# Leaving out the last 16 of TensorE's 48 dummy tasks in a four-layer diffusion transformer kernel

## The diff under test

Stream 7 has 32 tasks and not 48. The 16 that go are the last: seven in layer 1's top-k stage, the first of them right before layer 3's value projection, two beside layer 1's MLP, and seven in layer 2. The order of all other tasks is what it was.

```diff
-WARM_N = 48
+WARM_N = 32
...
 MERGE = (
     "061760610716006006161011717016000000126720707207767101712613212001603463013021171513124031330001605016110100701061702710"
-    "221111271074013033707103170057011101101001010011100100100010112001216202701410110310707077603303071617577088701182088776"
-    "127710118868710718882681967920106941930107609909693009199703910301510111101700011011101716001107110000101072002072111260"
-    "202340201111230413010030311103501330150100010112172101021017121113403310030107510110100101010010011100000101001010010100"
-    "11111111110111"
+    "221111271074013033707103170057011101101001010011100100100010112001216202701410110310707077603303071617577088701182088761"
+    "210118868101888268196920106941930106099096930091990391030151011110100011011101160011011000010102002021112602023402011112"
+    "3041301003031110350133015010001011212101021011211134033100301051011010010101001001110000010100101001010011111111110111"
 )
```

## What the kernel has to compute

```python
# layers 0 to 2, each with its own masks, biases and modulation from silu(cond)
x = x + gate * (self_attention(modulate(ln(x))) @ w_so)        # 16 heads of 16
x = x + gate * (cross_attention(modulate(ln(x)), ctx) @ w_co)  # 77 context tokens
x = x + gate * mlp(modulate(ln(x)))                            # gelu, swiglu, gelu
# layer 1's cross attention keeps the 16 largest scores of each row
top_s, top_i = jax.lax.top_k(scores, 16)
attn = jax.nn.softmax(top_s, axis=-1)
# layer 3: attention to the context, then three experts and a gate
combined = jnp.concatenate([nx, evidence, anchor], axis=-1)
router_probs = jax.nn.softmax(combined @ router_W + router_b, axis=-1)
h = jax.nn.silu(jnp.einsum('btc,ecr->bter', combined, e_w1) + e_b1)
routed = jnp.sum((jnp.einsum('bter,erh->bteh', h, e_w2) + e_b2) * router_probs[..., None], axis=-2)
g = jax.nn.sigmoid(jax.nn.silu(combined @ gate_w1 + gate_b1) @ gate_w2 + gate_b2)
x = x + g * (routed @ out_w + out_b)
```

## The kernel as it stood

| | |
|---|---|
| time, median of 3 runs | 290.97 us (290.53 to 311.56) |
| the profiled execution | 290.83 us, its span 287.9 us |
| spans of the 8 cores | 284.8 to 288.1 us |
| granted clock, mean of each core | 0.996 to 1.000 |
| TensorE, VectorE, ScalarE, GpSimd busy | 90%, 61%, 57%, 17% of the span |
| dummy matmuls (L809) | 192 instructions, 29.7 us busy |

### Its profile

One profiled execution on the slowest core, in us unless ns is written; L12 is line 12 of the kernel. 1 busy time (PEld: TensorE's weight loads), 2 busy tenths in 40 slices (PEclk: granted clock), 3 DMA queues, 4 the chain that ended last, 5 costly groups with the idle time before them and its releaser, 6 DMA issues. The chain is left out here.

```text
span 287.9 us, 6418 instructions; the slowest of 8 cores (284.8 to 288.1 us)
## 1 busy us (share of the span) xinstructions
PE 257.9 (90%) x2356; PEld 210.9 (73%) x2356; DVE 176.1 (61%) x689; ACT 164.0 (57%) x646; POOL 49.4 (17%) x82
## 2 busy tenths in 40 slices
PE   3488998998999999989998999899988898999994
PEld 2485765777789778778468889766666697898993
DVE  0387779789843457699995453477867823513415
ACT  2425768258464398558779231498767464553621
POOL 4141000000132101244455030200101120000000
PEclk9999999999999999999999999999999999999999
DMA  6799993005999293000009500810000000000001
GB/s 160 199 326 330 357 339 127 2 1 128 315 313 373 79 357 159 0 1 5 2 0 356 231 2 1 281 67 0 2 3 0 3 0 0 2 0 2 0 0 36
DMA packets 6406, 32.83 MB, mean 114 GB/s; under 512 B 1547, under 2 KB 3176, under 8 KB 4840
## 3 DMA queue, kind: packets, MB, share of 16 engines
q1 hardware_dynamic: 6088, 31.91, 32.9%
q10 hardware_dynamic: 288, 0.53, 0.8%
HBM read 32.16 MB, written 0.27 MB: 113 GB/s over the span
## 5 line engine op out<-in xcount | busy, mean ns | idle before, releaser
L1017 ACT ACTIVATE probs<-bank,nmax 128x77 f32<-128x77 f32 (+2 forms) x192 | 68.9, 402 | 20.7 <-DVE nmax L1282 9.3
L866 PE MATMUL bank<-ident,probs 128*128 128x128 f32 (+1 forms) x256 | 37.8, 278 | 3.2 <-ACT probs L1017 2.4
L602 PE MATMUL bank<-hT,w_odd 128*128 128x128 f32 x288 | 39.3, 277 | 1.3 <-ACT hT L911 1.2
L554 POOL TENSOR_TENSOR rstd<-ve,mhalf 128x1 f32<-128x1 f32 (+1 forms) x21 | 11.6, 551 | 159.8 <-DVE ve L1101 159.8
L866 PEld LDWEIGHTS bank<-ident,probs 128*128 128x128 f32 (+1 forms) x256 | 28.6, 144 | 13.5 <-ACT probs L1017 5.9
L602 PEld LDWEIGHTS bank<-hT,w_odd 128*128 128x128 f32 x288 | 35.3, 191 | 3.0 <-ACT hT L911 1.7
L1017 ACT ACTIVATION_READ_ACCUMULATOR probs<-bank,nmax 128x1 f32 x160 | 36.6, 229 | 0.0
L809 PE MATMUL bank<-ident 128*128 128x128 f32 x192 | 29.7, 288 | 1.6 <-POOL ident L535 1.5
L602 PE MATMUL bank<-hT,w_even 128*128 128x128 f32 x224 | 29.5, 286 | 1.6 <-ACT hT L911 1.1
L602 PEld LDWEIGHTS bank<-hT,w_even 128*128 128x128 f32 x224 | 27.6, 199 | 4.0 <-ACT hT L911 1.8
L809 PEld LDWEIGHTS bank<-ident 128*128 128x128 f32 x192 | 25.5, 197 | 5.8 <-issue 3.1
(11 more groups left out here) (185 smaller groups left out, 460.8 us busy)
## 6 DMA issues: line engine op xcount, KB each, us to landing
w_even<-in_w SPq DMA_DIRECT2D x1, 4096.0 KB, 15.5
w_odd<-in_w SPq DMA_DIRECT2D x1, 3072.0 KB, 23.1
w_even<-in_w3a SPq DMA_DIRECT2D x3, 1024.0 KB, 11.7
w_odd<-in_ada SPq DMA_DIRECT2D x1, 2304.0 KB, 19.8
w_more<-in_w3b SPq DMA_DIRECT2D x1, 2057.0 KB, 26.7
w_even<-in_w SPq DMA_DIRECT2D x1, 2048.0 KB, 30.9
w_odd<-in_w SPq DMA_DIRECT2D x1, 2048.0 KB, 13.1
w_more<-in_ada SPq DMA_DIRECT2D x1, 1792.0 KB, 10.3
```

Source lines behind the costliest of these rows:

```text
L554: nc.gpsimd.tensor_tensor(rstd[0:rows, k:k + 1], ve[0:rows, k:k + 1], mhalf[0:rows, :], ALU.pow).then_inc(rstd_ready, 1)
L602: last = nc.tensor.matmul(dst, x, y, start=(n == 0), stop=(n == len(pairs) - 1))
L866: last = nc.tensor.transpose(b_[0:keys, at:at + P], probs[:, score_slot(scores), src:src + keys], ident[:, :])
L1017: last = nc.scalar.activation(probs[:, r, x * width:(x + 1) * width], score_bank(t)[:, x * width:(x + 1) * width], ACT.Exp, bias=nmax[:, r ...
```

## Expected

It took VectorE as the limit in the top-k stage and TensorE back to back at two tasks on the chain. Savings of 0.9 + 0.3 = 1.2 us took 290.97 to about 289.8 us, range 288.7 to 291.9 us.

## Measured

New time over old: 1.0061, so slower.

The kernel got slower, by a little: 292.16 us, the median of 20 executions, against 290.48 us before. The ratio is 1.0061, with a 95% interval of 1.0041 to 1.0081. The profiled execution took 294.16 us, with a span of 292.4 us, so it shows the loss near its largest (the slowest of the 20 took 294.29 us).

The account below looks back on a forecast made before the run.

Parts of the forecast that it names:

- The step that failed: TensorE's clock, whole kernel: expected to hold at 1.00 without the tasks, having fallen only at the end, to 0.71.
- The estimate of the busy time: Layer 2, 210 to 220 us: without the one task there, TensorE is still about 7.3 us busy.
- way to a slower kernel: Near 217 us: clock falls once to 1.2 GHz, some 5 us of TensorE work takes 10, ending at about 295 us.
- its chances: Whole kernel's time: faster by over 2% 0.02, within 2% 0.90, slower by over 2% 0.08.
- The top-k stage: 128 to 150 us, seven tasks: VectorE is the limit, so TensorE should wait instead; 0.3 us allowed together with layer 2's attention.
- the two tasks that the chain went through: At 179.63 and 183.00 us, where TensorE runs back to back: 0.45 us each, 0.9 us saved.
- the rest: Top-k stage and the last five tasks, in layer 2's attention stages: together 0.3 us saved, an estimate.
- The places that the prediction went through: Seven tasks in the top-k stage, one after it hidden in a 0.55 us wait, two on the chain, five in layer 2's attention.

## Looking back

### Why the prediction was wrong

The main cause: without its last three dummy tasks, in layer 2's cross attention, TensorE's clock falls to 1.2 GHz on most cores somewhere between 212 and 240 us (five to seven of eight in the profiled executions of the three kernels that lacked them), which costs such a core 1.2 to 4.5 us, and the kernel's time is that of the slowest of eight cores. With only these three left out of the kernel before, the ratio was 1.0058 (1.0032 to 1.0084), against 1.0061 for all sixteen. With only these three put back into the changed kernel, it was 0.998 (0.9956 to 1.0005). The prediction said 289.8 us with a range up to 291.9 us; measured were 292.16 us against 290.48 us.

The step that failed is the clock. The prediction noticed the risk and set it aside, since the clock had fallen only at the very end, after TensorE had had no work for a while, and since it would still be busy about 7.3 us from 210 to 220 us. Both are weak reasons. The end of the kernel shows that no work at all lets the clock fall; it doesn't show that little work keeps it. The estimate of the busy time was good: over the same code TensorE was busy 7.49 us of 10 after the change, against 7.93 us before. What it doesn't support is that this holds the clock, since with the same 7.49 us one core fell and another did not. And the kernel before never ran with less than it had, so its row of full clocks couldn't say how near the edge it was. Before the fall on the changed kernel's slowest core, no gap was long: 0.87, 0.57, 0.24 and 0.53 us within about 3 us. That it is the work, and not the tasks' place and waits, was shown directly: with all sixteen tasks in place but moving 4 columns instead of 128, the clock fell too, and the ratio was 1.0101. And where a core kept its clock without the three tasks, cross attention took 13.37 us, as before the change. The Trainium skill's page "TensorE: Matmul & The Clock Gate", Part 1, says that the gate is set by how busy the array has been lately. The run with 4 columns agrees, at its ratio of 1.0101.

As its way to a slower kernel the prediction named one fall near 217 us that makes some 5 us of work take 10, and ends at 295 us. The place was about right. The size was near in part by luck: on the slowest core of the profiled execution, which took 294.16 us, two falls in layer 2 cost 2.65 + 1.42 = 4.1 us, and a third in the top-k stage, which the prediction had not thought of, 1.87 us. Its range ended at 291.9 us and left this way out, and as 295 us is still within 2% of the time before, none of its chances is that of a fall. It also thought of the fall as all or nothing. In fact every core draws for itself: in one execution core 5 kept its clock and ended after 286.2 us, and core 6 ended after 292.4 us. The median of all cores' spans rose only from 286.7 to 287.4 us, that of the slowest of eight from 288.55 to 290.2 us. The Trainium skill's page "TensorE: Matmul & The Clock Gate", Part 1, also says that the activity is watched in a rhythm that does not start with the kernel. That two cores with the same 7.49 us of work in the same stretch of code differ fits this; no run here sets the phase by itself.

The top-k stage was judged rightly as far as the gain goes. VectorE sets the pace there (busy 9.50 us of 10 from 140 to 150 us before), and on a core with a steady clock the stage's end did not move: from the kernel's second pair of transposes of xh (the normalised tokens, which TensorE turns at the head of each stage) to the pair behind the stage it took 137.06 us before (core 0) and 137.07 us after (core 5). The clock falls there as well, at 0.3 or 1.9 us inside the stage and 0.7 us right behind it. But with only the eight tasks of that part left out the kernel took 289.79 us, ratio 0.9955, so this is not what made the change slow. In the profiled execution three cores fell both inside the stage and in layer 2, and two of them, at 292.0 and 292.4 us, were by far the slowest.

The gain was sized too large as well. The prediction took 0.45 us off the path for each of the two tasks that the chain went through, 0.9 us, and 0.3 us for the rest. On the same two cores the last such transposes, at the head of layer 3, came 241.75 us behind the second pair before, and 241.47 us after the change: 0.28 us in place of 1.2 us. Where the first of the two tasks had stood, TensorE now waits 0.37 us for VectorE's normalised tokens, and the transposes behind it start no earlier: a second chain, through the residual and the normalisation, had run beside the first one and was as long. The second task gave 0.24 of its 0.45 us (3.70 us from these transposes to the scores before, 3.46 us after). The places that the prediction went through add up to 15 tasks: the second of the two beside layer 1's MLP, at 166.60 us, has no term. It was worth nothing, as the stretch that holds it took 4.98 us before and 4.97 us after.

### What to carry to other kernels

An instruction whose result nobody needs can still be doing something: it may hold TensorE's clock. Whether it does can't be read from a profile in which the clock never fell; look for the stretches where TensorE is least busy without it, and take it out only where the rest keeps the array at work. Time off the chain is worth what the next chain beside it leaves, so look for the releaser that came second before booking the whole duration. With eight cores and a risk that each draws for itself, judge a change by the slowest core over many executions and not by the typical core.

### What the runs showed of the hardware

- The clock fell behind stretches in which TensorE was busy 2.78 and 2.71 us of 4 us each, with no gap over 0.9 us. On another core of the same execution it stayed at 1.00 over the same code and the same work: 7.49 us busy of 10, from 210.19 to 220.19 us on the one and from 208.06 to 218.06 us on the other.
- It fell on a core for a few microseconds or for more than 10 us without a break (0.50 from 216 to 228 us, with the last eight tasks left out), at a price of 1.0 to 4.5 us for one fall in layer 2, and of 4.8 us once in the kernel whose tasks had almost no work. In the top-k stage, where VectorE sets the pace, it cost 0.3 or 1.9 us, and 0.7 us right behind it.
- A matmul of 4 columns through 32 columns of weights took its turn in the queue (0.29 us for four instructions, against 0.61 us) and did not hold the clock.
- A core can also fall at 16 to 24 us, in the part that all these kernels share. Two profiled cores did: 47.49 and 47.14 us passed between the second and third pair of transposes of xh, against 44.4 us on a typical core. Cores with a steady clock took 43.9 to 46.6 us there, so the price, some 3 us, is rough.
- Which of the last three tasks is needed, and whether the falls in one stage change the chance of a fall in a later one, was not tried.
